# A relational graph layer on one core: table sums issued five groups ahead instead of three, accumulator updates four groups behind instead of three

## The chip, the cores and the metric

The kernel runs on one core of a Trainium2 chip. The metric is the device time of one execution in microseconds (us). A core has five engines with a queue each, which run side by side and wait for each other through semaphores: TensorE (PE; PEld is its weight load), VectorE (DVE), ScalarE (ACT), GpSimd (POOL) and SyncE (SP). SyncE, ScalarE and GpSimd also issue DMA transfers.

## The reference

12,500 nodes with 32 features, 200,000 edges sorted by destination, 86 relations. Shortened:

```python
x = h[src]; y = h[dst]; c = w_comp[etype]
msg  = einsum('eb,ebo->eo', c, einsum('ei,bio->ebo', x, weight))      # 16 bases of 32 x 32
a    = tanh(relu(sum((x @ A1.T + b1) * (y @ A2.T + b2 + rel_emb[etype]), -1) / sqrt(32)))
nei  = segment_sum(a[:, None] * msg, dst)
curr = h[src[last_e]] @ self_loop_weight                              # last edge of each destination
out  = layernorm(h + relu(where(in_deg > 0, nei + curr, 0)))
```

## The kernel before, in words

The edges are cut into 261 groups of 768, and a group into six chunks of 128. Since they are sorted, the destinations of a chunk lie in a window of 21 nodes, those of a group in one of 128. A general path for other inputs stands beside it and is not taken here.

An opening makes tables (for each node and each relation, 49 numbers in three bf16 parts) and decodes the edges. Then a loop goes over the groups, six in a turn; the first turn (`peel`) and the last are written out. What is done for one group g:

- GpSimd gathers x rows of the sources by indirect DMA, one DMA a chunk, six slots ahead (`gather`, L550).
- TensorE's `lookup` (L827) multiplies one-hots of destination and relation with the table rows; with the transposes of L829 VectorE gets what it needs for the scores and the spreading.
- VectorE: `score` (product, reduction; L1081, L1085, with the one-hot for group g+2 between, L1055), `places` (L1112), `weights` (L1091, and after ScalarE's tanh L1093) and `spread` (L1101, two halves), which writes the moving operand of the scatter.
- TensorE's `scatter` (L842, two halves) multiplies x with it, ScalarE copies the result (`copy_z`, L680), TensorE's `weigh` (L849, L850) applies the 16 bases and the self loop, ScalarE copies again (`copy_h`, L687), TensorE's `place` (L855) puts the sums at their columns, and VectorE's `add_h` (L1119) adds them to the accumulator at the group's first node.

To spare GpSimd, four of six groups (`TAKEN`) have the x rows of their last chunk made another way: ScalarE makes one-hots from the sources' places (`hot`, L705 and L707, from rows that `load_places`, L695, brings by DMA), TensorE's `table_sum` (L867) multiplies them with x in three bf16 parts, 30 matmuls of 320 columns, and VectorE picks (`pick`, L1061) and reduces (`choose`, L1068). `split_x` (ScalarE, L717) and `leave_x` (VectorE, L1073) make the three parts of x within the first two groups.

Each engine's order is written out by hand. TensorE in the step of group g: scatter(g), lookup(g+2), place(g-2), weigh(g-1), and the table sum of group g+3 (`LEAD`) if that is a taken one. So of three steps two have a table sum. VectorE: score(g), places(g-2), weights(g), pick(g+1), add_h(g-3), choose(g+1), spread(g). ScalarE: tanh(g), copy_z(g-1), copy_h(g-2), hot(g+3), and at the end of `hot` the load of the places for two taken groups later.

Of the kernel before, what the change touches and what calls it, by code (L numbers as in the profile page):

```python
# [34 lines left out]
def build(nc, x, src, dst, etype, weight, w_comp, w_self, a1_w, a1_b, a2_w, a2_b, rel_emb, src_cols, chunk_bases, base_rows, out):  # L35
    P = 128
# [70 lines left out]
    LEAD = 3  # L107
# [19 lines left out]
    assert QROW <= P and SLOTS % 2 == 0 and HSPAN == 2 * NPART * TB and SLOTS <= ENDG <= 2 * SLOTS and NTAKEN % VR == 0 and NTAKEN % HOTS == 0  # L127
# [10 lines left out]
    with ExitStack() as ctx:  # L138
# [401 lines left out]
        def _(pool):  # L540
# [61 lines left out]
        def _(act):  # L602
# [35 lines left out]
            for n in range(NPARTS + 2):  # L638
# [6 lines left out]
                if n >= 2:  # L645
                    cast_q(n - 2, 2)
            for n in range(-(-CPP // LBANK)):
# [49 lines left out]
            def hot(i, k, peel, end):  # L697
# [4 lines left out]
                act.wait_ge(hot_rows[o % VR], (turns - 1) * (16 * uses) + 16 * (o // VR) + 16)  # L702
                if not (peel and o < HOTS):
# [9 lines left out]
            def split_x(n, part):  # L713
                cols = slice(n * NT * D // SPIECE, (n + 1) * NT * D // SPIECE)
                if part > 0:
                    act.wait_ge(x_left, SPIECE * (part - 1) + n + 1)
                nc.scalar.copy(x3[part][:, cols], xr[:, cols] if part == 0 else x_rest[n]).then_inc(x_split, 1)  # L717
# [11 lines left out]
            with act.Else():  # L729
                for o in range(VR):  # L730
                    load_places(1, o)
                for n in range(SPIECE):
                    split_x(n, 0)

                def turn(i, groups, peel, end):
                    for k in range(groups):
# [8 lines left out]
                        if peel and k < 2:  # L745
                            for n in range(SPIECE):
                                split_x(n, k + 1)
# [18 lines left out]
        def _(pe):  # L766
# [90 lines left out]
            def table_sum(i, k, peel):  # L857
                m = taken(i, k, peel, False)
                o = ORDER[k % SLOTS]
                pe.wait_ge(hot_ready, m + 1)  # L860
                if peel and o == 0:
                    pe.wait_ge(x_split, 3 * SPIECE)
                if not (peel and o < HOTS):
                    pe.wait_ge(picked, m - HOTS + 1)
                for t in range(HT):
                    for a in range(3):
                        last = nc.tensor.matmul(table_ps[o % HOTS], f_hot[:, o % HOTS, t * P:(t + 1) * P], x3[a][:, t * HW:(t + 1) * HW],  # L867
                                                start=(t == 0 and a == 0), stop=(t == HT - 1 and a == 2))
                last.then_inc(table_summed, 1)
# [19 lines left out]
            with pe.Else():  # L889
                def turn(i, groups, peel, end):  # L890
                    for k in range(groups):
                        g = i * SLOTS + k
                        scatter(g, k, peel and k < 2)
                        if not (end and k >= groups - 2):
                            lookup(g + 2, k + 2, row_use(i, k + 2))
                        if not (peel and k < 2):
                            place(g - 2, k - 2)
                        if not (peel and k < 1):
                            weigh(g - 1, k - 1)
                        if taken(i, k + LEAD, peel, end) is not None:  # L900
                            table_sum(i, k + LEAD, peel)
# [21 lines left out]
        def _(dve):  # L923
# [146 lines left out]
            def leave_x(n, part):  # L1070
                cols = slice(n * NT * D // SPIECE, (n + 1) * NT * D // SPIECE)
                dve.wait_ge(x_split, SPIECE * part + n + 1)
                nc.vector.tensor_tensor(x_rest[n], xr[:, cols] if part == 0 else x_rest[n], x3[part][:, cols], ALU.subtract).then_inc(x_left, 1)  # L1073

# [12 lines left out]
            def weights(g, k, first):  # L1087
# [3 lines left out]
                nc.vector.tensor_tensor(f_w[:, k % 2, :, 0, :], s_ps[k % 2], f_last[:, bass.ds(g * FC, FC)].rearrange("p (c o) -> p c o", o=1).broadcast_to([P, FC, WIN]), ALU.mult)  # L1091
                dve.wait_ge(tanh_ready, g + 1)
# [71 lines left out]
            with dve.Else():  # L1164
                def turn(i, groups, peel, end):
                    for k in range(groups):
                        g = i * SLOTS + k
                        ahead = None if end and k >= groups - 2 else row_use(i, k + 2)
                        if not (peel and k < 3):
                            base = window_base(g - 3)  # L1170
# [7 lines left out]
                        if not (peel and k < 3):  # L1178
# [18 lines left out]
                for g in range(NG - 3, NG):  # L1197
# [73 lines left out]
```

## Time and profile before

| | |
|---|---|
| runs | 2167.55, 2170.03, 2170.35 us; median 2170.03 |
| profiled execution | 2170.6 us, its span 2168.4 us |
| busy, share of the span | PE 1986.2 us (92%), PEld 1505.9 (69%), DVE 1348.9 (62%), ACT 785.7 (36%), POOL 1339.7 (62%) |
| granted TensorE clock, mean | 0.839 |
| matmuls of table sums (L867) | 3360 + 1680, in 168 sums of 30 |

The engine rows are times in which an instruction of the engine was under way; matmuls are pipelined, so that a busy PE is not one at its peak. The granted clock is the TensorE clock as a share of 2.4 GHz; 0.50 is 1.2 GHz. Columns of rows are told where a view first stands. In a row `out<-in` names the tiles (`q` stands for several tiles in one buffer: the scatter's operand, the place rows; `qr` likewise for one-hots and parts of x), xN is a count of instructions, and what stands in brackets is the idle time of the engine before it and what ended it.

### The profile page before, as it was taken

The page shows a single profiled execution, that of the slowest core. Times are in us where ns is not written, and L with a number is a line of the kernel's source. Part 1 is how long each engine was busy: PE and PEld are TensorE (multiplying, and loading weights), DVE is VectorE, ACT ScalarE, POOL GpSimd, SP SyncE. Part 2 cuts the span into 40 slices and gives each one's busy share as a digit, 9 for nine tenths or more (in the row PEclk, how much of TensorE's full clock was granted, in tenths as well). Part 3 has the DMA queues.
Part 4 walks back from the last instruction along what each step waited for, and adds up shares of the span by engine and source line. Part 5 has one row for each costly group of instructions (what it writes and reads, how often), then busy time and mean ns, then how long its engine had stood idle before and what let it go on. Part 6 is the DMA issues. An engine that isn't in the chain of part 4 may idle for free.

```text
span 2168.4 us, 75739 instructions
## 1 busy us (share of the span) xinstructions
PE 1986.2 (92%) x27174; PEld 1505.9 (69%) x27174; DVE 1348.9 (62%) x2807; ACT 785.7 (36%) x1451; POOL 1339.7 (62%) x1416
## 2 busy tenths in 40 slices
PE   2799999999999999999999999999999999999997
PEld 2577777676777677777767777777677776777776
DVE  7666566566656665665665666656666566666564
ACT  6343333333333333333333333333333333333321
POOL 7566666666666665666666666666666566666641
PEclk8588888898888888988888888889888888898875
DMA  7333333333333333333333333333333233333311
GB/s 188 69 75 76 67 66 79 70 68 69 74 70 67 69 79 65 70 76 72 68 68 72 73 68 68 77 68 69 76 71 70 63 75 75 67 69 74 70 37 30
DMA packets 233286, 155.88 MB, mean 72 GB/s; under 512 B 147545, under 2 KB 211277, under 8 KB 233083
## 3 DMA queue, kind: packets, MB, share of 16 engines
q1 hardware_dynamic: 162520, 76.34, 15.0%
q0 software_dynamic: 44640, 22.94, 10.1%
q10 hardware_dynamic: 26096, 56.21, 8.7%
q8 instruction: 18, 0.29, 0.1%
q14 instruction: 12, 0.10, 0.0%
HBM read 148.45 MB, written 6.78 MB: 72 GB/s over the span
## 4 chain that ended last, share of the span: by engine, by line
PE 85%; DVE 7%; issue 4%; DVEq 2%; DMA 1%; SPq 1%; ACT 0%; ACTq 0%
PE ps L867 38%; PE ps L842 16%; PE ps L849 10%; PE ps L827 8%; DVE q L1101 5%; PE ps L855 5%; PE ps L850 3%; PE ps L829 3%; DVEq L1106 1%; PE ps L918 1%; DVE f_x L1068 1%; DMA xr<-in_x 1%; DVE acc L1119 1%; ACT q L634 0%; DMA q_table<-q 0%
## 5 line engine op out<-in xcount | busy, mean ns | idle before, releaser
L550 POOL DMA_INDIRECT f_x<-in_x,f_src x1395 | 1328.5, 952 | 765.4 <-issue 399.0
L867 PE MATMUL ps<-qf,qr 125*128 125x320 bf16 x3360 | 793.4, 332 | 0.0
L1101 DVE TENSOR_TENSOR q<-ps,f_sa 128x1008 f32<-128x1008 f32 x522 | 606.0, 1203 | 8.1
L867 PE MATMUL ps<-qr 125*128 125x320 bf16 x1680 | 552.8, 329 | 0.0
L842 PE MATMUL ps<-q,f_x 128*32 128x84 f32 (+1 forms) x12528 | 390.3, 262 | 128.2 <-DVE q L1101 117.9
L867 PEld LDWEIGHTS ps<-qf,qr 125*128 125x128 bf16 x3360 | 346.5, 107 | 168.2
L842 PEld LDWEIGHTS ps<-q,f_x 128*32 128x32 f32 x12528 | 300.7, 118 | 202.8 <-DVE q L1101 132.0
L680 ACT COPY f_z<-ps 128x315 f32<-128x315 f32 x522 | 196.2, 430 | 534.5 <-PE ps L842 534.5
L1119 DVE TENSOR_TENSOR acc<-acc,ps 32x128 f32 x261 | 73.4, 281 | 431.3 <-PE ps L855 431.3
L849 PEld LDWEIGHTS ps<-wz,f_z 128*126 128x126 f32 x2088 | 297.8, 221 | 62.4 <-ACT f_z L680 33.0
L849 PE MATMUL ps<-wz,f_z 128*126 128x32 f32 x2088 | 327.8, 305 | 0.0
L1061 DVE SCALAR_TENSOR_TENSOR f_sel<-iota_r,f_hcol,ps 128x320 f32<-128x320 f32 x168 | 92.0, 547 | 266.5 <-PE ps L867 266.5
L867 PEld LDWEIGHTS ps<-qr 125*128 125x128 bf16 x1680 | 181.2, 108 | 89.9
L687 ACT COPY f_h<-ps 126x32 f32<-126x32 f32 x261 | 48.5, 186 | 529.6 <-PE ps L850 529.6
L707 ACT ACTIVATE qr<-qr,ones 125x1280 bf16<-125x1280 bf16 x168 | 228.8, 1362 | 5.5
L705 ACT ACTIVATE qr<-q,iota_neg 125x1280 bf16<-125x1280 f16 x168 | 229.0, 1363 | 0.0
L827 PEld LDWEIGHTS ps<-f_rhs,f_oh 128*128 128x128 bf16 x4698 | 162.9, 104 | 59.1 <-issue 53.2
L827 PE MATMUL ps<-f_rhs,f_oh 128*128 128x49 bf16 x4698 | 193.6, 197 | 8.2 <-DVE f_oh L1055 8.2
L673 ACT ACTIVATE f_th<-f_sc 128x6 f32<-128x6 f32 x261 | 52.8, 202 | 263.3 <-DVE f_sc L1085 254.0
L1068 DVE TENSOR_REDUCE f_x<-f_sel 128x32 f32<-128x320 f32 x168 | 117.4, 699 | 5.3
L855 PE MATMUL ps<-f_pl,f_h 126*32 126x128 f32 x522 | 119.5, 316 | 0.6 <-ACT f_h L687 0.6
L1093 DVE SCALAR_TENSOR_TENSOR f_sa<-f_th,ps 128x126 f32<-128x126 f32 x261 | 72.5, 278 | 75.2 <-ACT f_th L673 74.9
(125 smaller groups left out, 1036.5 us busy)
## 6 DMA issues: line engine op xcount, KB each, us to landing
q<-source_places ACTq DMA_DIRECT2D x168, 320.0 KB
f_rows<-edge_relation SPq DMA_DIRECT2D x261, 144.0 KB
f_rhs<-q_table SPq DMA_DIRECT2D x1560, 9.2 KB
f_x<-in_x,f_src POOLq DMA_INDIRECT x1395
f_rows<-edge_window_row SPq DMA_DIRECT2D x261, 48.0 KB
f_src<-in_src_cols SPq DMA_DIRECT2D x256, 3.0 KB, 1.9
q_table<-q SPq DMA_DIRECT2D x5, 643.1 KB
out<-qr SPq DMA_DIRECT2D x5, 280.0 KB
```

The costliest lines, as they stand in the source:

```text
L550: return nc.gpsimd.indirect_dma_start(into, None, table, bass.IndirectOffsetOnAxis(ap=index, axis=0))
L680: nc.scalar.copy(f_z[:, k % 2, :, h * HC:(h + 1) * HC, :].rearrange("p b c n -> p c b n"), z_ps[k % 2][h][:, 0:HC * ZC].rearrange("p (c b ...
L705: nc.scalar.activation(f_hot[:, o % HOTS, :], f_vr[0:NPART, o % VR, :], ACT.Square, bias=iota_neg[0:NPART, 0:1]).then_inc(hot_squared, 1)
L707: nc.scalar.activation(f_hot[:, o % HOTS, :], f_hot[:, o % HOTS, :], ACT.Relu, bias=ones[0:NPART, 0:1], scale=-1.0).then_inc(hot_ready, 1)
L827: nc.tensor.matmul(vq_ps[k % 2][:, c, :], f_oh[:, k % 2, c * P:(c + 1) * P], f_rhs[:, k % RS, c, a, :], start=(a == 0), stop=(a == 2))
L842: last = nc.tensor.matmul(z_ps[k % 2][h][j * D:(j + 1) * D, c * ZC + lo:(c + 1) * ZC], f_x[:, k % SLOTS, h * HC + c, 0:D], fw2[:, k % 2, h ...
L849: nc.tensor.matmul(hw_ps[k % 2], f_z[:, k % 2, 1 + b].rearrange("p c n -> p (c n)"), wz[:, b, :], start=(b == 0), stop=False)
L855: nc.tensor.matmul(h_ps[k % 2], f_h[:], f_pl[:, k % 2, :], start=True, stop=True).then_inc(placed, 1)
L867: last = nc.tensor.matmul(table_ps[o % HOTS], f_hot[:, o % HOTS, t * P:(t + 1) * P], x3[a][:, t * HW:(t + 1) * HW], start=(t == 0 and a == ...
L1068: nc.vector.tensor_reduce(f_x[:, k % SLOTS, FC - 1, 0:D], f_sel[:].rearrange("p h d -> p d h"), AX_X, ALU.add).then_inc(chosen, 1)
L1101: nc.vector.tensor_tensor(f_w[:, k % 2, chunks, 1:NB + 1, :], vq_ps[k % 2][:, chunks, 0:NB].rearrange("p c (b o) -> p c b o", o=1).broadca ...
L1119: nc.vector.tensor_tensor(window, window, h_ps[k % 2], ALU.add).then_inc(h_added, 1)
```

## The change

The table sum of a taken group is issued five groups ahead instead of three; a whole one still stands in one step, so that now the first of three steps has none, where it was the third. TensorE places before it looks up. VectorE adds the sum of group g-4 instead of g-3, makes the last-edge weights ahead of `places`, and picks ahead of the second half of the weights. The places are loaded one step ahead of their one-hots and ahead of them in ScalarE's queue. The split of x begins earlier on ScalarE, and its subtractions are GpSimd's.

```diff
-    LEAD = 3
+    LEAD = 5
+    CYCLE = 3
...
             with pool.Else():
+                def leave_x(n, part):
+                    cols = slice(n * NT * D // SPIECE, (n + 1) * NT * D // SPIECE)
+                    pool.wait_ge(x_split, SPIECE * part + n + 1)
+                    nc.gpsimd.tensor_tensor(x_rest[n], xr[:, cols] if part == 0 else x_rest[n], x3[part][:, cols], ALU.subtract).then_inc(x_left, 1)
+
+                pool.wait_ge(tables, TABLES * 16)
+                for part in range(2):
+                    for n in range(SPIECE):
+                        leave_x(n, part)
...  ScalarE
+            for n in range(SPIECE):
+                split_x(n, 0)
             for n in range(-(-CPP // LBANK)):
...
                 nc.scalar.activation(f_hot[:, o % HOTS, :], f_hot[:, o % HOTS, :], ACT.Relu, bias=ones[0:NPART, 0:1], scale=-1.0).then_inc(hot_ready, 1)
-                if o + VR < NTAKEN:
-                    load_places(turns, o + VR)
-                elif not end:
-                    load_places(turns + 1, o % VR)
...
+                        if taken(i, k + LEAD + 1, peel, end) is not None:
+                            load_places(i + (k + LEAD + 1) // SLOTS, ORDER[(k + LEAD + 1) % SLOTS])
                         if taken(i, k + LEAD, peel, end) is not None:
                             hot(i, k + LEAD, peel, end)
...  TensorE
                         scatter(g, k, peel and k < 2)
+                        if not (peel and k < 2):
+                            place(g - 2, k - 2)
                         if not (end and k >= groups - 2):
                             lookup(g + 2, k + 2, row_use(i, k + 2))
-                        if not (peel and k < 2):
-                            place(g - 2, k - 2)
                         if not (peel and k < 1):
                             weigh(g - 1, k - 1)
-                        if taken(i, k + LEAD, peel, end) is not None:
-                            table_sum(i, k + LEAD, peel)
+                        for ahead, first, stop in ((), ((LEAD, 0, 3 * HT),), ((LEAD, 0, 3 * HT),))[k % CYCLE]:
+                            if taken(i, k + ahead, peel, end) is not None:
+                                table_sum(i, k + ahead, peel, first, stop)
...  VectorE
+                        last_weights(g, k, peel and k < 2)
                         if not (peel and k < 2):
                             places(g - 2, k - 2, peel and k < 4)
-                        weights(g, k, peel and k < 2)
                         if coming:
                             pick(i, k + 1, peel)
-                        if not (peel and k < 3):
-                            add_h(g - 3, k - 3, base, peel and k == 3)
+                        weights(g, k)
+                        if not (peel and k < 4):
+                            add_h(g - 4, k - 4, base, peel and k == 4)
                         if coming:
                             choose(i, k + 1, peel)
-                        if peel:
-                            for n in range(SPIECE if k < 2 else 0):
-                                leave_x(n, k)
                         spread(g, k)
```

TensorE's queue in the first step of a turn, from the end of its scatter. Before: lookup, place, weigh, and a table sum.

```order
L827 MATMUL ps<-f_rhs,f_oh 128x49 [waits rows_loaded2]
L827 MATMUL ps<-f_rhs,f_oh 128x49 x17
L829 MATMUL ps<-ident,f_oh 128x21 x6
L855 MATMUL ps<-f_pl,f_h 32x128 [waits pl_ready,h_copied]
L847 ISA
L849 MATMUL ps<-wz,f_z 126x32 [waits z_copied]
L849 MATMUL ps<-wz,f_z 126x32 x3
L850 MATMUL ps<-ws,f_z 126x32
L860 ISA
L864 REGISTER_ALU [waits hot_ready]
L867 MATMUL ps<-qf,qr 128x320 [waits picked]
```

After: place, lookup, weigh, and then the next scatter's waits.

```order
L866 MATMUL ps<-f_pl,f_h 32x128 [waits pl_ready,h_copied]
L834 REGISTER_ALU
L835 ISA [waits onehots]
L838 MATMUL ps<-f_rhs,f_oh 128x49 [waits rows_loaded2]
L838 MATMUL ps<-f_rhs,f_oh 128x49 x17
L840 MATMUL ps<-ident,f_oh 128x21 x6
L858 ISA
L860 MATMUL ps<-wz,f_z 126x32 [waits z_copied]
L860 MATMUL ps<-wz,f_z 126x32 x3
L861 MATMUL ps<-ws,f_z 126x32
L846 ISA
L849 REGISTER_ALU [waits h_copied,z_copied]
```

The place now stands ahead of the lookup, and the table sum has left this step for the next.

VectorE's queue in the first step of a turn, from `places` (`f_pl`) to the first half of `spread` (`q<-ps,f_sa`). Before:

```order
L1112 TENSOR_SCALAR f_pl<-iota_r,f_off 126x128
L1090 REGISTER_ALU
L1091 ISA [waits scattered]
L1091 TENSOR_TENSOR q<-ps,f_last 128x6x21
L1093 SCALAR_TENSOR_TENSOR f_sa<-f_th,ps 128x126 [waits tanh_ready]
L1060 REGISTER_ALU
L1061 ISA [waits table_summed]
L1061 SCALAR_TENSOR_TENSOR f_sel<-iota_r,f_hcol,ps 128x320
L1119 ISA [waits h_added,placed]
L1119 TENSOR_TENSOR acc<-acc,ps 32x128
L1068 TENSOR_REDUCE f_x<-f_sel 128x32 [waits picked]
L1101 TENSOR_TENSOR q<-ps,f_sa 128x3x336 [waits sa_ready]
```

After:

```order
L1100 TENSOR_TENSOR q<-ps,f_last 128x6x21
L1123 REGISTER_ALU
L1124 ISA [waits placed]
L1124 TENSOR_SCALAR f_pl<-iota_r,f_off 126x128
L1074 REGISTER_ALU
L1075 ISA [waits table_summed]
L1075 SCALAR_TENSOR_TENSOR f_sel<-iota_r,f_hcol,ps 128x320
L1105 SCALAR_TENSOR_TENSOR f_sa<-f_th,ps 128x126 [waits tanh_ready]
L1131 ISA [waits h_added,placed]
L1131 TENSOR_TENSOR acc<-acc,ps 32x128
L1082 TENSOR_REDUCE f_x<-f_sel 128x32 [waits picked]
L1113 TENSOR_TENSOR q<-ps,f_sa 128x3x336 [waits sa_ready]
```

The last-edge weights (`q<-ps,f_last`) and the pick (`f_sel`) have moved ahead; the add to `acc` keeps its two waits, but for a place that is one group older.

ScalarE's queue in the second step of a turn, from tanh (`f_th`) to the one-hot activations (`qr`). Before:

```order
L672 REGISTER_ALU
L673 ACTIVATE f_th<-f_sc 128x6 [waits score_ready]
L680 COPY f_z<-ps 128x3x5x21 [waits weighed,scattered]
L680 COPY f_z<-ps 128x3x5x21
L687 COPY f_h<-ps 126x32 [waits placed,weighed]
L704 REGISTER_ALU [waits hot_rows1]
L705 ACTIVATE qr<-q,iota_neg 125x1280 [waits table_summed]
L706 REGISTER_ALU
L707 ACTIVATE qr<-qr,ones 125x1280 [waits hot_squared]
L695 ISA
L695 DMA q<-source_places 128x1280
```

After:

```order
L691 REGISTER_ALU
L692 ACTIVATE f_th<-f_sc 128x6 [waits score_ready]
L699 COPY f_z<-ps 128x3x5x21 [waits weighed,scattered]
L699 COPY f_z<-ps 128x3x5x21
L706 COPY f_h<-ps 126x32 [waits placed,weighed]
L714 ISA
L714 DMA q<-source_places 128x1280
L721 ISA
L725 ISA [waits hot_rows0]
L726 ACTIVATE qr<-q,iota_neg 125x1280 [waits table_summed]
L727 REGISTER_ALU
L728 ACTIVATE qr<-qr,ones 125x1280 [waits hot_squared]
```

The load of the places (DMA) has moved from behind the two activations to ahead of them.

## Rows read from the trace of the kernel before

**Rows 1.** Page part 4, the chain that ended last: shares of the span by engine.

```profile
PE 85%; DVE 7%; issue 4%; DVEq 2%; DMA 1%; SPq 1%; ACT 0%; ACTq 0%
```

**Rows 2.** The chain in order of time, pieces: start us, us, what.

```profile
92.38 6.84 PE ps L867 x30
...
1004.99 1.20 PE ps L842 x43
1007.34 0.99 PE ps L849 x8
1008.66 4.18 PE ps L867 x30
1017.49 1.21 DVE q L1101
1021.16 1.84 PE ps L849 x8
...
2075.15 7.02 PE ps L867 x30
```

**Rows 3.** Timeline, TensorE and VectorE: start, us, instruction [idle before <-releaser].

```profile
1014.77 0.41 PE L855 MATMUL ps<-f_pl,f_h 126*32 126x128 f32 x2
1015.33 0.28 DVE L1119 TENSOR_TENSOR acc<-acc,ps 32x128 f32 x1 [1.76 <-PE ps L855]
1015.64 0.69 DVE L1068 TENSOR_REDUCE f_x<-f_sel 128x32 f32<-128x320 f32 x1
1016.36 2.32 DVE L1101 TENSOR_TENSOR q<-ps,f_sa 128x1008 f32<-128x1008 f32 x2
1017.62 0.73 PE L842 MATMUL ps<-q,f_x 128*32 128x105 f32 x24 [1.12 <-DVE q L1101]
1018.74 0.73 PE L842 MATMUL ps<-q,f_x 128*32 128x105 f32 x24 [0.39 <-DVE q L1101]
```

**Rows 4.** Who waited for whom: us in total, times, longest us.

```profile
DVE acc L1119 <- PE ps L855: 431.3, 261, 3.8
PE ps L842 <- DVE q L1101: 117.9, 116, 7.9
```

**Rows 5.** Stretches: busy us of PE, PEld, DVE, ACT, POOL; granted clock; DMA.

```profile
98.00:2101.00 2003.00, 1888.55 (x26212) 1420.99 (x26209) 1242.56 (x2598) 717.64 (x1339) 1264.74 (x1338) 0.86 0.33 70
1000.74:1012.77 12.03, 12.03 (x145) 8.87 (x145) 8.51 (x19) 4.05 (x8) 9.29 (x10) 1.00 0.35 80
1016.50:1019.40 2.90, 1.39 (x49) 1.00 (x49) 2.90 (x5) 2.82 (x3) 2.29 (x3) 0.99 0.47 87
1019.40:1023.60 4.20, 4.20 (x38) 3.59 (x38) 2.99 (x7) 0.93 (x5) 3.05 (x4) 0.50 0.64 138
2104.80:2128.00 23.20, 21.91 (x288) 18.98 (x289) 14.06 (x28) 3.69 (x14) 0.00 (x0) 0.50 0.01 2
```

**Rows 6.** Timeline, TensorE, near the end: a scatter that follows weigh.

```profile
2113.84 0.53 PE L842 MATMUL ps<-q,f_x 128*32 128x105 f32 x7 [0.32 <-issue]
```

**Rows 7.** Groups, ScalarE's two one-hot activations: busy us, mean ns | idle.

```profile
L705 ACT ACTIVATE qr<-q,iota_neg 125x1280 bf16<-125x1280 f16 x168 | 229.0, 1363 | 0.0
L707 ACT ACTIVATE qr<-qr,ones 125x1280 bf16<-125x1280 bf16 x168 | 228.8, 1362 | 5.5
```

**Rows 8.** GpSimd's gathers: as a group, one in the loop, one in the opening.

```profile
L550 POOL DMA_INDIRECT f_x<-in_x,f_src x1395 | 1328.5, 952 | 765.4 <-issue 399.0 <-PE ps L842 365.2 <-DMA f_src<-in_src_cols 1.2
...
1016.17 0.94 POOL L550 DMA_INDIRECT f_x<-in_x,f_src  x1 [0.31 <-issue]
...
40.00 2.15 POOL L550 DMA_INDIRECT f_x<-in_x,f_src  x1 [0.31 <-issue]
```

**Rows 9.** GpSimd and VectorE, subtractions as groups; GpSimd's idle in the opening.

```profile
L592 POOL TENSOR_TENSOR qf<-qf,mean 125x640 f32<-125x640 f32 x5 | 6.3, 1265 | 0.4
L1073 DVE TENSOR_TENSOR q<-q,qf 125x1600 f32<-125x1600 f32 x1 | 1.8, 1820 | 0.0
...
69.21 1.80 POOL L550 DMA_INDIRECT f_x<-in_x,f_src  x1 [13.31 <-PE ps L842]
```

More of the change, by code:

```diff
@@ L126, in build @@
     assert SLOTS % RS == 0 and SLOTS % 2 == 0 and 0 < LASTC <= FC and PLACES <= P and KL <= P and R < QP and QW_ROWS >= WIN and N == NPART * NT == GC * NT and E == GC * GN and N % ZB == 0 and NT % QB == 0 and NT % HB == 0
-    assert QROW <= P and SLOTS % 2 == 0 and HSPAN == 2 * NPART * TB and SLOTS <= ENDG <= 2 * SLOTS and NTAKEN % VR == 0 and NTAKEN % HOTS == 0
+    assert QROW <= P and SLOTS % 2 == 0 and HSPAN == 2 * NPART * TB and SLOTS <= ENDG <= 2 * SLOTS and NTAKEN % VR == 0 and NTAKEN % HOTS == 0 and SLOTS % CYCLE == 0 and all(k % CYCLE < 2 for k in TAKEN) and 3 * NTAKEN == 2 * SLOTS
     assert HCOL + GWIN <= 512 and HWCOL + D <= 512 and HW <= 512
@@ L646, in _, with split_x @@
                     cast_q(n - 2, 2)
+            def split_x(n, part):
+                cols = slice(n * NT * D // SPIECE, (n + 1) * NT * D // SPIECE)
+                if part > 0:
+                    act.wait_ge(x_left, SPIECE * (part - 1) + n + 1)
+                nc.scalar.copy(x3[part][:, cols], xr[:, cols] if part == 0 else x_rest[n]).then_inc(x_split, 1)
+            for n in range(SPIECE):
+                split_x(n, 0)
             for n in range(-(-CPP // LBANK)):
@@ L702, in hot @@
                 act.wait_ge(hot_rows[o % VR], (turns - 1) * (16 * uses) + 16 * (o // VR) + 16)
+                if peel and o == 0:
+                    act.wait_ge(x_split, 3 * SPIECE)
                 if not (peel and o < HOTS):
@@ L729, in _ @@
             with act.Else():
-                for o in range(VR):
-                    load_places(1, o)
                 for n in range(SPIECE):
-                    split_x(n, 0)
+                    split_x(n, 1)
                 def turn(i, groups, peel, end):
@@ L742, in turn @@
                             copy_h(g - 2, k - 2, peel and k == 2)
+                        if taken(i, k + LEAD + 1, peel, end) is not None:
+                            load_places(i + (k + LEAD + 1) // SLOTS, ORDER[(k + LEAD + 1) % SLOTS])
                         if taken(i, k + LEAD, peel, end) is not None:
                             hot(i, k + LEAD, peel, end)
-                        if peel and k < 2:
+                        if peel and k == 0:
                             for n in range(SPIECE):
-                                split_x(n, k + 1)
+                                split_x(n, 2)
                 turn(0, SLOTS, True, False)
@@ L855, in place, with table_sum @@
                 nc.tensor.matmul(h_ps[k % 2], f_h[:], f_pl[:, k % 2, :], start=True, stop=True).then_inc(placed, 1)
-            def table_sum(i, k, peel):
+            def table_sum(i, k, peel, first, end):
                 m = taken(i, k, peel, False)
                 o = ORDER[k % SLOTS]
[L860 to L869, printed above, removed]
+                if first == 0:
+                    pe.wait_ge(hot_ready, m + 1)
+                    if peel and o == 0:
+                        pe.wait_ge(x_split, 3 * SPIECE)
+                    if not (peel and o < HOTS):
+                        pe.wait_ge(picked, m - HOTS + 1)
+                for n in range(first, end):
+                    t, a = n // 3, n % 3
+                    last = nc.tensor.matmul(table_ps[o % HOTS], f_hot[:, o % HOTS, t * P:(t + 1) * P], x3[a][:, t * HW:(t + 1) * HW],
+                                            start=(n == 0), stop=(n == 3 * HT - 1))
+                if end == 3 * HT:
+                    last.then_inc(table_summed, 1)
             with pe.If(general > 0):
@@ L1085, in score, with last_weights @@
                 nc.vector.tensor_reduce(f_sc[:, k % 2, :], f_prod[:], AX_X, ALU.add).then_inc(score_ready, 1)
-            def weights(g, k, first):
+            def last_weights(g, k, first):
                 if not first:
@@ L1091, in weights @@
                 nc.vector.tensor_tensor(f_w[:, k % 2, :, 0, :], s_ps[k % 2], f_last[:, bass.ds(g * FC, FC)].rearrange("p (c o) -> p c o", o=1).broadcast_to([P, FC, WIN]), ALU.mult)
+            def weights(g, k):
                 dve.wait_ge(tanh_ready, g + 1)
@@ L1196, in _ @@
                 turn(TURNS, ENDG, False, True)
-                for g in range(NG - 3, NG):
+                for g in range(NG - 4, NG):
                     base = window_base(g)
```

13 lines of the change are left out of this document (2 added, 11 removed).

## The prediction

> **What bounds the kernel now.** I read the chain of waits first, then the list of who waits for whom, then one cycle of the loop in the chain in order of time and in the timeline, then the granted clock by stretches. The chain is on TensorE for 85% of the span [rows 1]: the time is what TensorE takes for its queue, at the clock that it is granted, plus the places where it waits. The queue repeats every three groups: two groups have a table sum (30 matmuls of 320 columns), one has none. The first table sums of the first and of the last such cycle start at 92.38 and 2075.15 us, 83 cycles apart: 23.89 us a cycle [rows 2].
>
> One step at the full clock (1.00, 2.4 GHz): scatter starts at 1004.99 and the table sum at 1008.66, which lasts 4.18 [rows 2]. So the small matmuls of a group take 3.67 us and a table sum 4.18. Three steps of one and two of the other are 19.37 us; the cycle takes 4.5 us more. Two things make up the difference.
>
> First, a wait. After the step without a table sum, scatter stands 1.12 us and then, between its halves, 0.39 us for VectorE's spread [rows 3]; over the run this is 117.9 us [rows 4]. VectorE is late because it stood for `place` of three groups ago, which TensorE runs one step earlier: place at 1014.77, add at 1015.33 after an idle of 1.76 us, choose, and only then spread, whose first half takes 1.21 us [rows 2, 3]. VectorE stood 431.3 us in front of that add [rows 4]. Behind a table sum the lateness is covered by 4.18 us of matmuls; without one nothing covers it.
>
> Second, the clock. In 1016.50 to 1019.40, where TensorE was busy 1.39 us of 2.90, it was still 0.99; in 1019.40 to 1023.60 it was 0.50 (1.2 GHz), though TensorE was busy throughout [rows 5]. Over the loop the mean is 0.86 [rows 5], so 28% of 2003 us = 561 us, 6.7 us in each of 84 cycles, ran at the lower level. There `weigh` takes 1.84 us instead of 0.99 [rows 2], so such time is worth 46% of itself: 3.1 us a cycle. A smaller piece stays: where scatter follows `weigh` directly it must wait for ScalarE's copy, 0.32 us [rows 6]. Check: 19.37 + 0.32 + (1.12 + 0.39 - 0.32) + 3.1 = 23.98, against 23.89 measured.
>
> The Trainium skill (TensorE: Matmul & The Clock Gate, "A second HAM failure mode: psum-queue depth-cycling") says that short idles between groups of matmuls are enough to make the clock swing between its levels and that each swing costs throughput. The fall right behind the two waits agrees; by that rule the 0.32 us that stays might do as well, which is the first rival below.
>
> **The change part by part.**
>
> *VectorE adds the sum of four groups ago.* The add then needs a `place` that stands before the lookup of two steps ago, and VectorE could not start the group without that lookup anyway. So the add no longer waits. What is late next is VectorE's chain behind its own lookup. I put TensorE's scatter of the step without a table sum at 0: its lookup ends at about 2.4, ScalarE's copy of the weighed sum comes at 3.7 us and holds, ahead of the tanh that VectorE needs, the two activations for the one-hots, 1.363 + 1.362 us [rows 7], and now, before them instead of behind them, the issue of a place load (no row prices it alone; an estimate of 0.3 us, from the 0.31 us between two of GpSimd's issues [rows 8]). Tanh is then at about 7.2, and add, choose (0.69) and the first half of spread (1.21) [rows 2, 3] bring it to 9.8. The scatter that needs it stands at 3.67 + 0.32 + 3.67 + 4.18 = 11.8. Two microseconds to spare; the other two groups of the cycle have more, since spread of each may start a step earlier than it is needed. The wait of 1.19 us goes whole. If that cover is gone, some or all of the 1.19 us comes back.
>
> *Tables five ahead, place before lookup.* The 168 table sums and all small matmuls stay, so TensorE's work is the same 19.37 us. The step that has no table sum is another one of three, and the pick of each sum finds it finished for several steps. The one-hots must still be there when TensorE reaches the sum: by the same count they are made at 7.0, and the sum starts at 3.99 + 3.67 = 7.7. That is 0.7 us to spare; if the place load lands late the wait is on TensorE, and I price it from nothing to 1.4 us (one activation). The load is issued one step ahead of its use rather than about three; I take 0.
>
> *The split of x.* Four subtractions of 125 x 1600 leave VectorE's opening and go to GpSimd. A subtraction of 125 x 640 took GpSimd 1.265 us [rows 9], so 1600 should take 3.2 and four 12.6, and GpSimd was idle there for 13.31 us [rows 9]. The first tanh comes later for it, the first spreads earlier. Bounds: VectorE's 4 x 1.82 us gained [rows 9], GpSimd's 12.6 us lost; nearest to nothing, since the chain passes back and forth between both engines. I take 0.
>
> *Cycle after.* Without a wait, 19.37 + 0.32 = 19.69 us. What is not in any row is whether the clock holds, since between two pairs of table sums TensorE now has two steps of small matmuls, 7.7 us, without the idle. For it: in the loop the fall stands behind the waits, and 1000.74 to 1012.77, with the 3.67 us of small matmuls between two table sums, is all 1.00 [rows 5]. Against it: in 2104.80 to 2128.00 TensorE did the small matmuls alone, busy 21.91 us of 23.20, and stayed at 0.50 throughout [rows 5]: this work, at that pace, does not bring the clock up. Bounds: no fall, 0; a fall in each cycle as costly as now, 3.1 us. I take a fall in one of four cycles, nearer to none because the idle goes from 1.51 to 0.32 us: 0.8 us, so 20.5 us a cycle.
>
> *Sum.* Of 84 cycles I count 82, as the first and the last run at the low level before and after. 82 x (23.89 - 20.5) = 278 us. The profiled execution took 2170.6 us (span 2168.4 and 2.2 around it), as good as the median of the runs, 2170.03. 2170.6 - 278 = 1893; rounded, 1890 us.
>
> GpSimd is the next bound. A gather has its own 0.94 us and 0.31 to the next [rows 8], so 16 gathers in a cycle take about 20.0 us, 82 x 3.9 = 319 us below now: 1852. It may run up to six groups ahead, so that a TensorE at 19.69 would feel it only late. At 20.5 it does not.
>
> **The rivals.**
>
> *The clock falls in each cycle as now.* Only the wait goes: 82 x 1.19 = 98 us, 2073. For it speaks the stretch at the end, where small matmuls alone stayed at 0.50; against it, that no full-clock stretch of the rows falls without an idle of over a microsecond before it. Falls in half of the cycles give 1950.
>
> *The new order brings a new wait, and the change doesn't do what it says.* ScalarE has to make the one-hots in the 4 us between the copy and the sum, 0.7 us to spare, with the place load issued first. If it is late by as much as VectorE was, the idle of 1.2 us is back, the clock falls as now, and the cycle is 23.9: 2170.
>
> *Slower: GpSimd's gathers stretch.* VectorE's work stands in less time, and the gathers issue beside it. The point from which this decides is a slot of 23.89 / 16 = 1.49 us instead of 1.25. In the opening one gather took 2.15 us [rows 8]. If one in three of the loop's became like it, the mean slot would be 0.31 + (2 x 0.94 + 2.15) / 3 = 1.65 us, the cycle 26.4 and the time 2170 + 82 x 2.5 = 2375. Against it: beside VectorE's work in the loop they kept their 952 ns on average [rows 8].
>
> The Trainium skill (SBUF — State Buffer, "Who interferes with whom") says why it could be: some copies and tensor-scalar operations of VectorE take the port that it shares with GpSimd and hold it for the whole instruction, and GpSimd writes its transfers' descriptors through it. In the loop no run here shows it; the long gather of the opening would fit.
>
> **How the numbers follow.** No fall to falls in half of the cycles, 1826 (82 x 4.2 saved) to 1955: 0.74, with 1890 in it. The falls in most cycles, 1955 to 2090: 0.16. The new wait, about 2050 to 2180: 0.06. Stretched gathers: 0.04. For 8 in 10 the range takes the first case and the greater part of the second: 1825 to 2040; the first case alone is 1826 to 1955. Faster by over 0.2%, which is about what a measurement of this kernel can tell from no change: 0.74 + 0.16 and half of the new wait, 0.93; within it 0.02; slower 0.05, the stretched gathers and the worst of the new wait.
>
> **What would show it.** Right: VectorE's idle before the add falls from 431.3 us to nearly nothing; TensorE's wait for spread from 117.9 to under 20; the mean clock of the loop above 0.93; the cycle near 20.5 us; GpSimd's wait for scatter, 365.2 us [rows 8], falls to some tens. The step of the clock is wrong if the loop's mean stays at 0.86 with TensorE free of waits. The ScalarE step is wrong if table sums wait for the second activation, the GpSimd step if gathers take over 1.1 us in the loop, the opening if the first table sum starts much after 80 us (two of them now come in the first three groups). The whole is wrong if the cycle is above 23 us.

## The result and the profile after

The changed kernel took 1910.63 us (median of 4 runs, 1902.9 to 1916.12) against 2168.79 us of the kernel before on the same chip: a ratio of 0.881, 95% interval 0.8776 to 0.8844. The forecast was 1890. (An execution more than 1.5% above the fastest of its kernel counts as slow and is left out of medians and ratios; here that is one, of the kernel with two matmuls more.) The wait went as described, but three terms of the cycle were mis-sized: TensorE's work came out 0.90 us below its term, the idle that stays 0.20 above and the falls of the clock 1.03 above. They nearly cancel, so that the time came within 1.1% of the forecast is in part luck.

The chain that ended last, as in [rows 1], shares by engine and then by line:

```profile
PE 93%; ACT 2%; issue 2%; DVE 1%; DMA 1%; SPq 0%; ACTq 0%; DVEq 0%
```

TensorE now holds 93% of the chain (85% before). The waits, in us in total, times and longest:

```profile
DVE f_sa L1105 <- ACT f_th L692: 224.9, 101, 3.0
...
POOL f_x L551 <- PE ps L853: 82.1, 54, 7.6
...
PE ps L853 <- ACT f_h L706: 37.6, 82, 0.5
...
PE ps L838 <- DVE f_oh L1069: 20.0, 1, 20.0
...
PE ps L853 <- DVE q L1113: 7.9, 4, 3.4
...
DVE acc L1131 <- PE ps L866: 3.2, 3, 1.3
```

VectorE's wait in front of the add fell from 431.3 us [rows 4] to 3.2, TensorE's wait for spread (q) from 117.9 to 7.9, GpSimd's for scatter from 365.2 [rows 8] to 82.1. What is left to TensorE's scatter is ScalarE's copy of the weighed sum, 0.46 us once in each of 82 cycles. VectorE now stands 224.9 us for tanh, which comes behind the one-hots, but TensorE doesn't feel it.

The first table sum, one cycle and the next, and the first sum of the last cycle, in the chain in order of time (start, us, what), to be held against [rows 2]:

```profile
84.33 5.77 PE ps L879 x29
...
996.69 4.18 PE ps L879 x30
...
1004.24 4.18 PE ps L879 x30
1008.42 1.03 PE ps L853 x41
...
1010.46 0.99 PE ps L860 x8
1011.46 0.34 PE ps L861 x2
1011.80 0.02 issue
1011.82 0.19 ACT f_h L706
1012.02 0.23 issue
1012.24 1.41 PE ps L853 x41
...
1015.19 1.84 PE ps L860 x8
...
1017.59 6.89 PE ps L879 x30
...
1027.84 4.18 PE ps L879 x30
...
1812.50 4.18 PE ps L879 x30
```

(The view of the first piece ends at 90 us, so its length is cut there.) From one table sum to the next it is 7.55 us (996.69 to 1004.24), where the step of before was 3.67 + 4.18 = 7.85 [rows 2]. Then scatter stands 0.44 us for the copy (1011.80 to 1012.24), and behind it the clock falls: weigh takes 1.84 instead of 0.99, the table sum 6.89 instead of 4.18. The windows of the same piece (us, busy us of the five engines, granted clock, DMA share, GB/s), with the whole loop first:

```profile
98.00:1840.00 1742.00, 1700.69 (x26201) 1327.29 (x26194) 1241.56 (x2602) 705.80 (x1342) 1268.11 (x1340) 0.90 0.38 81
1008.35:1012.70 4.35, 3.89 (x108) 3.48 (x111) 3.03 (x8) 1.18 (x4) 3.29 (x4) 1.00 0.25 42
1012.70:1015.19 2.49, 2.49 (x63) 2.04 (x52) 0.00 (x0) 2.46 (x3) 1.89 (x2) 0.53 0.87 193
1015.19:1020.50 5.31, 5.31 (x23) 3.91 (x23) 5.06 (x11) 3.60 (x8) 3.92 (x5) 0.50 0.30 60
```

The reader sees the two levels: 1.00 up to and through the short idle, then 0.53 and 0.50, that is 1.2 GHz, though TensorE is busy throughout. Over the loop the clock is 0.90 (0.86 before, [rows 5]).

Why a step is shorter shows the timeline (start, us, engine, line, operation, in brackets the idle before):

```profile
1009.27 0.27 PE L866 MATMUL ps<-f_pl,f_h 126*32 126x128 f32 x1
1009.28 0.34 PE L853 MATMUL ps<-q,f_x 128*32 128x105 f32 x2
1009.39 0.27 PE L866 MATMUL ps<-f_pl,f_h 126*32 126x128 f32 x1
1009.59 0.63 PE L838 MATMUL ps<-f_rhs,f_oh 128*128 128x49 bf16 x18
```

Place (L866) now runs inside the last matmuls of scatter (L853). Behind lookup it had 0.34 us of the chain of before for itself:

```profile
1007.00 0.34 PE ps L855 x2
```

Of these 0.30 us (7.85 to 7.55) are gone in each of three steps.

The opening, in the timeline:

```profile
54.65 3.21 POOL L578 TENSOR_TENSOR qr<-xr,qf 125x1600 f32<-125x1600 f32 x1
56.30 11.41 DVE L1069 TENSOR_SCALAR f_oh<-f_rows,iota_p 128x768 bf16<-128x768 bf16 x2 [2.88 <-issue]
...
64.15 3.01 POOL L578 TENSOR_TENSOR q<-q,qf 125x1600 f32<-125x1600 f32 x1
...
67.48 0.91 PE L838 MATMUL ps<-f_rhs,f_oh 128*128 128x49 bf16 x18 [19.95 <-DVE f_oh L1069]
```

GpSimd's four subtractions, of which the first and the last are shown, take the 3.2 us each that were estimated, one right behind the other. But VectorE's two one-hots, of which one takes about 0.4 us elsewhere, span 11.41 us and end only when GpSimd is done (67.16 us); the first lookup stands 19.95 us for them. The Trainium skill (SBUF — State Buffer, "Who interferes with whom") says that VectorE and GpSimd share a port that one of them holds for a whole instruction; this agrees, with VectorE as the one that is kept out, and that over four instructions of GpSimd and not one. That the port is the reason is the skill's account; the runs show who waits for whom. GpSimd's gathers did not suffer:

```profile
L551 POOL DMA_INDIRECT f_x<-in_x,f_src x1395 | 1328.8, 953 | 504.0 <-issue 420.7
```

953 ns of one, 952 before [rows 8].

Where the 267.3 us between the two spans (2168.4 and 1901.1) are: the first table sum starts at 84.33 instead of 92.38 (8.05; it now comes two groups earlier), the 83 cycles from it to the sum at 1812.50 take 20.82 us each instead of 23.89 (254.6), and what follows is 4.65 us shorter.

### The profile page after: what moved, and what is told of

The parts are those of the page before. It is cut to its first block, busy times and chain, and to the rows that moved or that the text cites. A ratio compares the mean times of both kernels' runs of the same rounds, so it can differ in the third digit from the quotient of the medians.

```text
span 1901.1 us, 75782 instructions
## 1 busy us (share of the span) xinstructions
PE 1787.5 (94%) x27174; PEld 1403.4 (74%) x27174; DVE 1353.1 (71%) x2803; ACT 773.3 (41%) x1451; POOL 1352.5 (71%) x1420
## 4 chain that ended last, share of the span: by engine, by line
PE 93%; ACT 2%; issue 2%; DVE 1%; DMA 1%; SPq 0%; ACTq 0%; DVEq 0%
PE ps L879 42%; PE ps L853 16%; PE ps L860 15%; PE ps L838 8%; PE ps L861 5%; PE ps L840 3%; PE ps L866 2%; PE ps L932 1%; DMA xr<-in_x 1%; ACT f_h L706 1%; DVE f_oh L1069 1%; ACT q L645 0%; DMA f_rhs<-q_table 0%; SPq L481 0%; DVE qr L390 0%
## 5 line engine op out<-in xcount | busy, mean ns | idle before, releaser
L879 PE MATMUL ps<-qf,qr 125*128 125x320 bf16 x3360 | 766.2, 323 | 0.0
L853 PE MATMUL ps<-q,f_x 128*32 128x84 f32 (+1 forms) x12528 | 353.6, 251 | 48.1 <-ACT f_h L706 37.6
L853 PEld LDWEIGHTS ps<-q,f_x 128*32 128x32 f32 x12528 | 287.6, 112 | 102.7 <-issue 81.0
L860 PE MATMUL ps<-wz,f_z 128*126 128x32 f32 x2088 | 308.2, 294 | 0.0
L860 PEld LDWEIGHTS ps<-wz,f_z 128*126 128x126 f32 x2088 | 278.5, 208 | 7.9 <-issue 0.6
L1105 DVE SCALAR_TENSOR_TENSOR f_sa<-f_th,ps 128x126 f32<-128x126 f32 x261 | 73.3, 281 | 272.2 <-ACT f_th L692 224.9
L1090 DVE TENSOR_TENSOR f_prod<-ps,f_x 128x198 f32<-128x198 f32 x261 | 93.6, 358 | 208.4 <-PE ps L840 206.3
L838 PEld LDWEIGHTS ps<-f_rhs,f_oh 128*128 128x128 bf16 x4698 | 148.7, 99 | 76.9 <-issue 76.9
L838 PE MATMUL ps<-f_rhs,f_oh 128*128 128x49 bf16 x4698 | 178.0, 190 | 20.0 <-DVE f_oh L1069 20.0
L1069 DVE TENSOR_SCALAR f_oh<-f_rows,iota_p 128x768 bf16<-128x768 bf16 x261 | 122.4, 469 | 14.6 <-DMA f_rhs<-q_table 11.5
L861 PE MATMUL ps<-ws,f_z 32*126 32x32 f32 x522 | 112.2, 296 | 0.0
```

Of the source, the lines that this page charges most:

```text
L838: nc.tensor.matmul(vq_ps[k % 2][:, c, :], f_oh[:, k % 2, c * P:(c + 1) * P], f_rhs[:, k % RS, c, a, :], start=(a == 0), stop=(a == 2))
L853: last = nc.tensor.matmul(z_ps[k % 2][h][j * D:(j + 1) * D, c * ZC + lo:(c + 1) * ZC], f_x[:, k % SLOTS, h * HC + c, 0:D], fw2[:, k % 2, h ...
L860: nc.tensor.matmul(hw_ps[k % 2], f_z[:, k % 2, 1 + b].rearrange("p c n -> p (c n)"), wz[:, b, :], start=(b == 0), stop=False)
L861: nc.tensor.matmul(hw_ps[k % 2], f_z[0:D, k % 2, 0].rearrange("p c n -> p (c n)"), ws[:], start=False, stop=True).then_inc(weighed, 1)
L1069: nc.vector.tensor_scalar(f_oh[:, k % 2, :], f_rows[:, k % RS, :], iota_p[0:KL, 0:1], None, ALU.is_equal).then_inc(onehots, 1)
```

## The experiments

Times are medians; ratios are against the kernel before on the same chip, with their 95% interval. "Dense" is the length of a cycle in which the clock doesn't fall and nothing waits for gathers; cycles are those of the profiled execution, from one first table sum to the next.

| kernel | us | ratio | mean cycle | dense | cycles longer than dense by 0.25 us |
|---|---|---|---|---|---|
| changed kernel | 1910.6 | 0.881 (0.878–0.884) | 20.82 | 18.99 | 57 of 83 |
| two edits alone | 1823.6 | 0.841 (0.840–0.843) | 19.80 | 18.90–18.99 | 30, in part gathers |
| tables three ahead | 1850.3 | 0.852 (0.848–0.855) | 20.10 | 19.09 | 32 |
| split on VectorE | 1897.2 | 0.876 (0.874–0.878) | 20.68 | 18.99 | 55 |
| weigh first | 1829.9 | 0.844 (0.842–0.845) | 19.81 | 18.47 | 62, mostly gathers |
| tables spread evenly | 1835.0 | 0.845 (0.844–0.846) | 19.81 | 18.57 | 69, mostly gathers |
| loads behind one-hots | 1912.3 | 0.880 (0.879–0.882) | 20.87 | 18.99 | 59 |
| weigh first, 15 gathers | 1735.4 | 0.800 (0.799–0.801) | 18.65 | 18.47 | 7 |
| weigh first, split on VectorE | 1827.3 | 0.842 (0.841–0.843) | 19.80 | 18.47 | 62, mostly gathers |
| 1 matmul more | 1865.2 | 0.861 (0.859–0.864) | 20.37 | 19.13 | 73 |
| 2 matmuls more | 1854.6 | 0.859 (0.854–0.865) | 20.05 | 19.26 | 33 |
| 3 matmuls more | 1908.1 | 0.881 (0.879–0.883) | 20.80 | 19.40 | 32 |
| two edits, weigh first | 1826.4 | 0.843 (0.842–0.844) | 19.79 | 18.87–18.90 | 30, mostly gathers |

**The two edits alone**: the kernel before with

```diff
-                            base = window_base(g - 3)
+                            base = window_base(g - 4)
...
-                            add_h(g - 3, k - 3, base, peel and k == 3)
+                            add_h(g - 4, k - 4, base, peel and k == 4)
...
+                            place(g - 2, k - 2)
                         if not (end and k >= groups - 2):
                             lookup(g + 2, k + 2, row_use(i, k + 2))
-                            place(g - 2, k - 2)
```

> The kernel before with two edits alone: place ahead of lookup on TensorE, and VectorE adds the sum of four groups ago; tables stay three groups ahead, and the split of x, the order of picks and the place loads stay as they were. Theory (VectorE's wait for place was the loss, and these two edits lift it): the wait for the add falls from 431 us to under 20, a step is 7.55 us instead of 7.85, the cycle is within 0.5 us of the 20.82 of the changed kernel, the time 1880 to 1930 us. Rival (the tables five ahead are what frees TensorE): the cycle stays above 22.5 us and the time above 2060 us.

1823.55 us (1823.25 to 1824.54): faster than the expected 1880 to 1930, and 87 us faster than the whole change. VectorE's wait for the add is 7.2 us. These two edits are the gain, and the rest of the change takes some of it back. The two were not tried apart. The bound has moved; the chain from 980 to 1130 us, by line:

```profile
by line: POOL f_x L550 74.4%; issue 25.3%; POOLq L579 0.6%; POOLq L583 0.2%
```

It lies on GpSimd's gathers, and `f_prod`'s wait for gathered rows is 89.8 us.

**Tables three ahead**: the changed kernel with

```diff
-    LEAD = 5
+    LEAD = 3
...
-for ahead, first, stop in ((), ((LEAD, 0, 3 * HT),), ((LEAD, 0, 3 * HT),))[k % CYCLE]:
+for ahead, first, stop in (((LEAD, 0, 3 * HT),), ((LEAD, 0, 3 * HT),), ())[k % CYCLE]:
```

> The changed kernel with its tables three groups ahead instead of five, nothing else. Theory (the distance of the tables is not what gains): 1895 to 1930 us, within 1% of the changed kernel, though the third step of three is the one without a table sum again. Rival (five ahead is needed so that the pick never waits): VectorE's pick waits for table sums by over 150 us and the time is above 1980 us.

1850.33 us (1836.1 to 1853.67): 60 us faster than with five ahead, which was not expected. The scatter behind the step without a table sum still waits for ScalarE's copy, 34.6 us in all, so it isn't the idle that went. Its chain in order of time shows when the clock falls:

```profile
980.04 4.18 PE ps L879 x30
...
999.13 4.18 PE ps L879 x30
...
1018.19 4.18 PE ps L879 x30
...
1037.30 4.18 PE ps L879 x30
...
1096.56 6.77 PE ps L879 x30
...
1120.14 6.92 PE ps L879 x30
```

Cycles of 19.1 us (980.04, 999.13, 1018.19, 1037.30), and three cycles later one of 23.58 (1096.56 to 1120.14). This repeats through the whole loop: of every ten cycles three in a row, 21.1, 23.6 and 21.8 us, and one of 20.36. The changed kernel repeats too, in sevens: 18.99, 20.9, 21.7, 18.99, 21.0, 23.3, 21.8. The work and the idle are the same in each cycle. That made a third theory: the idle lets the clock fall only where it meets a rhythm of the chip, so the length of the cycle decides. It is tested further down.

**The split of x on VectorE again**: the changed kernel with `leave_x` moved back.

```diff
...  GpSimd
-                pool.wait_ge(tables, TABLES * 16)
-                for part in range(2):
-                    for n in range(SPIECE):
-                        leave_x(n, part)
...  VectorE
                     one_hot(k, k, 0)
+                for n in range(SPIECE):
+                    leave_x(n, 0)
...
                         spread(g, k)
+                        if peel and k == 0:
+                            for n in range(SPIECE):
+                                leave_x(n, 1)
```

> The changed kernel with the four subtractions of the split of x on VectorE again (two before the first group, two behind the first spread), nothing else. Theory (in the opening a one-hot of VectorE stood some 10 us behind GpSimd's four subtractions): the first scatter starts 7 to 9 us earlier than at 71.5 us, the time falls by 5 to 9 us, to about 1903. Rival (the opening waits for the rows from the table and not for GpSimd): the first scatter at 70 us or later, the time 1908 to 1915.

1897.2 us, below the expected 1903; the first scatter starts at 65.12 instead of 71.50 us (6.4, where 7 to 9 were expected), the first matmul of the first table sum at 77.76 instead of 84.26 (6.5), and the two one-hots take:

```profile
57.63 0.75 DVE L1059 TENSOR_SCALAR f_oh<-f_rows,iota_p 128x768 bf16<-128x768 bf16 x2 [2.87 <-issue]
```

0.75 us instead of 11.41. So the blocked opening is shown. Of the 13 us, 6.5 are the opening; the other half is the mean cycle (20.68 for 20.82), in which this edit takes no part and which changes from run to run.

**Weigh ahead of lookup** in the step without a table sum, so that ScalarE's copy comes during lookup:

```diff
+                        if k % CYCLE == 0 and not (peel and k < 1):
+                            weigh(g - 1, k - 1)
                         if not (end and k >= groups - 2):
                             lookup(g + 2, k + 2, row_use(i, k + 2))
-                        if not (peel and k < 1):
+                        if k % CYCLE and not (peel and k < 1):
                             weigh(g - 1, k - 1)
```

> The changed kernel with weigh ahead of lookup in the one step of three that has no table sum, so that lookup covers ScalarE's copy, nothing else. Theory (the idle of half a microsecond ahead of the next scatter is what lets the clock fall): the idle goes, the mean clock of the loop rises above 0.96, the cycle is the 20.0 us of GpSimd's gathers, the time 1850 to 1865 us. Rival A (two steps of small matmuls without a table sum let the clock fall, idle or not): the loop's mean clock stays near 0.90, the cycle 20.2 to 20.5, the time 1865 to 1890. Rival B (VectorE, which gets its lookup 1.3 us later, becomes late): TensorE waits for spread by over 50 us, the time above 1910.

1829.85 us, below the theory's 1850 to 1865. The theory's signs came: the clock of the loop is 0.97 (98 to 1640 us), no scatter waits for the copy, and rival B's wait for spread is 16.3 us and not over 50. The time is lower because the gathers' lead lasts for some seventeen cycles, most of them dense, 18.47 us. Behind these the gathers decide: the stretch with the count of gathers in brackets (us, busy us of GpSimd, clock, DMA share, GB/s), and the chain:

```profile
500.00:1700.00 1200.00, 907.56 (x960) 0.96 0.39 84
...
by line: POOL f_x L551 72.8%; issue 25.4%; PE ps L853 0.8%; POOLq L590 0.6%; PE ps L879 0.5%; POOLq L594 0.3%
```

960 gathers in 1200 us are one in 1.25 us, 20.0 us for the 16 of a cycle.

**One gather less**: that kernel with 15 gathers a cycle. It leaves out x rows that the result needs, so it is a measure of a bound and not a faster layer. Of its edit the line of the gathers (the counts that are waited for are lowered with it):

```diff
-for c in range(LASTC if end and k == groups - 1 else FC - 1 if k in TAKEN else FC):
+for c in range(LASTC if end and k == groups - 1 else FC - 1 if k < SLOTS else FC):
```

> The kernel with weigh ahead of lookup in the step without a table sum, with 15 gathers a cycle instead of 16: the sixth chunk of every third group isn't gathered in the loop and what the buffer holds is used in its place. Theory (GpSimd's gathers set that kernel's 19.81 us a cycle): the cycle falls to TensorE's own 18.5 us, 83 x 1.3 = 109 us less, about 1720 us. Rival (the clock or VectorE sets it): 1800 to 1830 us.

1735.41 us: 94 of the 109 us. The chain is TensorE's again (79% of it, GpSimd 8%), and its clock holds:

```profile
998.45 4.18 PE ps L879 x30
...
1016.92 4.18 PE ps L879 x30
...
1035.38 4.18 PE ps L879 x30
```

```profile
98.00:1640.00 1542.00, 1534.50 (x25811) 1224.27 (x25811) 1226.13 (x2565) 709.86 (x1324) 1159.96 (x1225) 0.99 0.41 90
```

Cycles of 18.47 us, 75 of 83 alike, at 0.99. Two things are shown at once. With 16 gathers GpSimd sets the cycle, at 20.0 us once its lead is used up. And two steps of small matmuls with no table sum between them don't bring the clock down when TensorE has no idle.

**Table matmuls spread evenly**: 20 behind each group, in the changed kernel.

```diff
-for ahead, first, stop in ((), ((LEAD, 0, 3 * HT),), ((LEAD, 0, 3 * HT),))[k % CYCLE]:
+for ahead, first, stop in (((4, 10, 30),), ((LEAD, 0, 20),), ((4, 20, 30), (LEAD, 0, 10)))[k % CYCLE]:
```

> The changed kernel with its 60 table matmuls of a cycle spread evenly: 20 behind each of the three groups instead of 30, 30 and none, so that no scatter follows weigh directly. Theory (the 0.46 us idle of TensorE in each cycle lets the clock fall, and without it GpSimd's 16 gathers set 19.8 us a cycle): as with weigh ahead of lookup, about 1835 us, loop clock 0.95 or more, no wait of scatter for ScalarE's copy. Rival (a group of small matmuls lets the clock fall whatever stands between): it stays near 1900 us with a loop clock of 0.90.

1835.03 us, as the theory said; the wait of scatter for the copy is gone, and the clock of the loop is 0.98:

```profile
98.00:1745.00 1647.00, 1602.28 (x25956) 1239.49 (x25948) 1243.38 (x2575) 696.84 (x1331) 1246.54 (x1313) 0.98 0.39 85
```

Its first dense cycles, fourteen of 18.57 us, show the same as weigh ahead of lookup by another order: without the idle no fall, until the waits for gathers come.

**Loads behind the one-hots**: in the changed kernel's ScalarE loop

```diff
-                        if taken(i, k + LEAD + 1, peel, end) is not None:
-                            load_places(i + (k + LEAD + 1) // SLOTS, ORDER[(k + LEAD + 1) % SLOTS])
                         if taken(i, k + LEAD, peel, end) is not None:
                             hot(i, k + LEAD, peel, end)
+                        if taken(i, k + LEAD + 1, peel, end) is not None:
+                            load_places(i + (k + LEAD + 1) // SLOTS, ORDER[(k + LEAD + 1) % SLOTS])
```

> The changed kernel with ScalarE's loads of places issued behind the one-hots again, as before the change; all else stays. Theory (the order of the loads is off the path, as the prediction took it): 1900 to 1915 us, as the changed kernel. Rival (the issue ahead of the one-hots holds up the next tanh, for which VectorE stood 225 us, and so TensorE's next cycle): 1870 to 1890 us.

1912.25 us: no difference, as the prediction took it.

**Weigh first and the split on VectorE**, both edits of above:

> The kernel with weigh ahead of lookup in the step without a table sum, and the split of x done with VectorE again. Theory (the split with GpSimd costs the opening some 13 us, whatever the loop is bound by): 1830 - 13 = 1817 us, first table sum near 78 us instead of 84 to 85. Rival (GpSimd's lead in the loop makes it up, as the loop waits for its gathers): 1828 to 1835 us.

1827.34 us, near the rival's figure. The first table sum came at 77.16 instead of 85.80 us, and the profiled executions stand 9.2 us apart (1823.9 and 1833.1), the medians only 2.5, with overlapping intervals. What the opening is worth at the end stays open between these.

**One, two and three matmuls more**: the changed kernel, in which the first matmul of a table sum is done once more in front of it; `range(1)` and `range(2 - o % HOTS)` in the other two.

```diff
+                for _ in range(1 - o % HOTS):
+                    nc.tensor.matmul(table_ps[o % HOTS], f_hot[:, o % HOTS, 0:P], x3[0][:, 0:HW], start=True, stop=True)
                 for n in range(first, end):
```

> The changed kernel with the first matmul of one of a cycle's two table sums done twice (the second overwrites the first, so nothing else changes): TensorE has 4.18 / 30 = 0.14 us more work in each cycle, 19.13 us instead of 18.99 where the clock doesn't fall. Theory (the same idle makes the clock fall more or less often by how the cycle's length meets a rhythm of the chip, which is why table sums five groups ahead cost more than three ahead): the time moves by far more than the work, to 1840 to 1880 us as with three ahead, whose cycle of 19.09 us is nearest. Rival (the distance of the table sums itself costs): 83 x 0.14 = 12 us more, 1920 to 1925 us.

> The changed kernel with the first matmul of both table sums of a cycle done twice: 0.28 us more work in each cycle, 19.27 us where the clock doesn't fall. Theory (the cycle's length against a rhythm of the chip): another pattern of falls again, anywhere from 1830 to 1950 us, not 23 us above the changed kernel but by chance. Rival (only the work counts): 83 x 0.28 = 23 us more, 1932 to 1937 us.

> The changed kernel with three more such matmuls in a cycle (two in one table sum, one in the other): 0.42 us more work, 19.41 us where the clock doesn't fall. Theory (the cycle's length against a rhythm of the chip): 1830 to 1960 us, and of the three kernels with more work at least one is faster than the changed kernel. Rival (only the work counts): 83 x 0.42 = 35 us more, 1943 to 1948 us.

1865.15, 1854.59 and 1908.11 us: all three do more work, and two are 45 and 56 us faster. Executions of one kernel differ too, most with two matmuls more: 1853 to 1879 us, and one of 1894. The wait in question is the same in the first as in the changed kernel (37.6 there):

```profile
PE ps L853 <- ACT f_h L706: 37.5, 82, 0.5
```

Its chain in order of time:

```profile
1000.93 4.08 PE ps L881 x30
...
1015.96 0.19 ACT f_h L706
1016.15 0.23 issue
1016.38 1.84 PE ps L853 x40
...
1019.74 1.10 PE ps L860 x8
...
1021.42 4.08 PE ps L881 x30
```

Here the clock falls behind the idle in nearly each cycle (scatter 1.84 us instead of 1.03), but is back within weigh (1.10), before the table sum: 68 of 83 cycles are 20.49 us, 1.36 over the dense 19.13. In the changed kernel it falls less regularly, and where it does the fall lasts into the table sum. With three matmuls more, cycles of 19.40 follow each other seven times, then five of 21 to 24 us. The rival, that only work counts, is refuted; nor does more work as such hold the clock up, since three matmuls more are no faster. The theory of a rhythm fits, but no run shows the rhythm itself. Refuted is also the other rival, that the distance of five itself costs the 60 us: a cycle 0.14 us longer gives back 45 of them with the distance unchanged. That the rest is the same cause wasn't shown.

**The two edits and weigh first**, on the kernel before:

> The kernel before with the add of four groups ago, place ahead of lookup, and weigh ahead of lookup in the step without a table sum. Theory (GpSimd's gathers set some 19.8 us a cycle, with or without TensorE's 0.46 us): as with the two edits alone, 1815 to 1825 us. Rival (its clock still falls enough to matter): 1790 to 1810 us.

1826.42 us, as the two edits alone: scatter's waits for the copy went from 27.8 us to 0.3 and the time didn't fall. GpSimd is the bound, and TensorE's idle costs nothing there. The fastest of all that compute the same is the two edits alone, 1823.55 us, 4.6% under the changed kernel.

## Why the prediction came out, point by point

- *The add no longer waits, and the wait of 1.19 us goes whole.* Right: 431.3 to 3.2 us, and 117.9 to 7.9 at TensorE. ScalarE's 0.7 us to spare held (no table sum waits for a one-hot), and so did the two microseconds before spread (in the closest of the three steps a spread that began at 997.76 us, with 1.2 us for its first half, was needed at 1000.87).
- *TensorE's work unchanged, 19.37 us a cycle.* Wrong by 0.9: 18.47, which the kernel with 15 gathers shows as a bare cycle. That place would hide in scatter's end when moved next to it was not foreseen: "TensorE's work is the same" took the instructions' count for their time.
- *The idle that stays, 0.32 us.* It costs 0.52 (18.99 - 18.47), 0.46 of it in the wait for the copy. At the end, from where the 0.32 came, scatter waited for the issue, not for the copy.
- *"I take a fall in one of four cycles": 0.8 us.* This is the step that failed most: 57 of 83 cycles are longer than 18.99, and the mean is 1.83 over it. Its sign, a loop clock above 0.93, did not come: 0.90. The argument for it, that the rows of before show falls only behind idles of over a microsecond, doesn't hold here: 0.44 us are followed by one. The idle that stays is followed by falls, and without it the clock is 0.99. The Trainium skill (TensorE: Matmul & The Clock Gate, "A second HAM failure mode: psum-queue depth-cycling") names short idles between groups of matmuls as a cause of such swings; these runs agree. What the prediction lacked is that the count of falls isn't a matter of the idle's length alone: the same idle cost between 1.0 (tables three ahead) and 1.83 us a cycle (with two matmuls more 0.8, but there gathers are 13% of the chain). The argument against, that small matmuls alone stayed at 0.50, doesn't hold either: in the changed kernel's last stretch, behind its last table sum, weigh goes from the lower level to the higher with small matmuls alone.

```profile
1847.09 1.84 PE ps L860 x8
...
1853.10 0.99 PE ps L860 x8
```

- *The cycle, 20.5.* 20.82 measured: 0.70 less by place and idle, 1.03 more by the clock. The sum, 278 us saved, was 267 between the profiled spans, and that near by errors of opposite sign.
- *The split of x, 0.* Wrong: 6.5 to 8.6 us later at the first table sum, in two pairs that differ in it alone (84.26 and 77.76, 85.80 and 77.16). Its mark, a first table sum after 80 us, came. GpSimd's 12.6 us were priced, but not that VectorE is held up beside them.
- *Loads of places, 0.* Right: 1912.25 with them put back.
- *GpSimd as next bound, 20.0 us and 1852.* The bound is there, and at 20.0 us a cycle (960 gathers in 1200 us). The kernels that reach it take 1824 to 1835, below 1852, since the lead is used up first and the mean cycle is 19.8. At 20.82 the changed kernel doesn't reach it, as the prediction said.
- *The rivals.* A fall in each cycle at the price of before (2073) and the new wait (2170) didn't come; gathers of the loop didn't stretch (953 ns).

## What to carry over

Where an engine's clock falls behind short idles (here 0.46 us), take the idle out, unless another engine is the bound already, and don't read a variant's worth from one cycle length: pad the cycle a little and see whether the time stays. When a bound moves, test the next one by leaving out a unit of its work (here one gather in 16: 94 us). And of a change of several parts run the parts: two of these edits alone gave 345 us, the whole 258.

## What was not expected of the hardware

- The falls of the clock repeat in fixed patterns of cycles (seven, ten, twelve), with the same work and the same 0.46 us idle in each; 0.14 us more work in a cycle made the kernel 45 us faster. What sets the rhythm was not measured.
- Two VectorE one-hots in bf16 took 11.41 us instead of 0.75 while GpSimd subtracted 125 x 1600 fp32 four times, and ended only when these were over.
- The two 0.27 us matmuls of place, between the last matmuls of scatter, made a step hardly longer: 0.30 of the 0.34 us that they had behind lookup went.
